# Aggregation of a two-layer graph network on one core: how the denominators are summed and how a third of the mask blocks arrives

**Profiler page.** One profiled execution on the slowest core, in us unless ns is written; L12 is line 12 of the kernel. 1 busy time (PEld: TensorE's weight loads), 2 busy tenths in 40 slices (PEclk: granted clock), 3 DMA queues, 4 the chain that ended last, 5 costly groups with the idle time before them and its releaser, 6 DMA issues. The chain is left out here.

```text
span 5304.0 us, 48231 instructions
## 1 busy us (share of the span) xinstructions
PE 3694.0 (70%) x15080; PEld 1640.7 (31%) x15080; DVE 4034.1 (76%) x6578; ACT 858.6 (16%) x2423; POOL 3212.2 (61%) x3145
## 2 busy tenths in 40 slices
PE   1800246546555517998998599979899798878987
PEld 1300112212221203444443244433334343333433
DVE  4699477666665627888887688879888888879887
ACT  0100010000000006776765100010000100010000
POOL 5200336777777763343333477767777677767777
PEclk9555578778877759999999799989999899989998
DMA  9992364444444419999998444444444444444443
GB/s 368 408 416 108 86 174 163 135 123 140 132 137 129 129 33 200 192 194 191 191 192 166 131 141 141 137 117 148 127 134 135 130 134 128 134 138 136 141 132 99
DMA packets 364045, 846.82 MB, mean 160 GB/s; under 512 B 100487, under 2 KB 178029, under 8 KB 363613
## 3 DMA queue, kind: packets, MB, share of 16 engines
q0 software_dynamic: 140752, 316.84, 27.6%
q1 hardware_dynamic: 173646, 436.97, 23.3%
q10 hardware_dynamic: 49392, 89.94, 5.5%
HBM read 601.13 MB, written 242.36 MB: 159 GB/s over the span
## 5 line engine op out<-in xcount | busy, mean ns | idle before, releaser
L2357 PE MATMUL c_wide<-c_choice,c_parts 128*128 128x512 fp8e4 x8232 | 1878.5, 386 | 289.1 <-DVE c_odd L2442 140.0
L2231 POOL DMA_INDIRECT c_ring<-table,near x1288 | 1293.5, 1004 | 446.0 <-issue 318.2
L2357 PEld LDWEIGHTS c_wide<-c_choice,c_parts 128*128 128x128 bf16 x8232 | 794.4, 99 | 1344.0 <-DVE c_odd L2442 203.4
L2442 DVE TENSOR_TENSOR c_even<-c_even,c_wide 128x1024 f32<-128x1024 f32 x672 | 816.9, 1216 | 6.5 <-DVE c_far L2520 0.9
L2442 DVE TENSOR_TENSOR c_odd<-c_odd,c_wide 128x1024 f32<-128x1024 f32 x644 | 782.9, 1216 | 49.9 <-PE c_wide L2357 47.4
L1514 PE MATMUL a_wide<-a_choice,a_parts 128*128 128x512 fp8e4 (+1 forms) x2058 | 494.6, 391 | 366.7 <-DVE a_hidden L1597 347.4
L1919 PE MATMUL b_agg<-b_mass,b_h_row 128*128 128x512 f32 (+1 forms) x1372 | 591.7, 569 | 162.8 <-DMA b_mass<-masks 162.4
L1880 ACT ACTIVATE b_mass<-b_onehot,mask_r 128x128 f32<-128x128 bf16 x2058 | 625.5, 388 | 259.9 <-DVE b_onehot L1942 259.8
L1393 POOL DMA_INDIRECT a_ring<-table_a,near x430 | 466.6, 1085 | 288.4 <-issue 114.9
L1858 POOL DMA_DIRECT2D b_mass<-masks x343 | 296.6, 865 | 543.3 <-ACT b_mass L1880 525.0
L1400 POOL DMA_INDIRECT masks<-a_value,a_cell x430 | 477.2, 1110 | 131.1 <-issue 130.5
(11 more groups left out here) (337 smaller groups left out, 3163.3 us busy)
## 6 DMA issues: line engine op xcount, KB each, us to landing
c_choice<-chosen SPq DMA_DIRECT2D x196, 896.0 KB
masks<-n_zeros SPq DMA_DIRECT2D x196, 784.0 KB, 7.9
b_mass<-masks POOLq DMA_DIRECT2D x343, 448.0 KB, 7.6
a_pick_row<-picks ACTq DMA_DIRECT2D x343, 256.0 KB
chosen<-a_choice SPq DMA_DIRECT2D x49, 896.0 KB
c_ring<-table,near POOLq DMA_INDIRECT x1288
c_source<-table SPq DMA_DIRECT2D x28, 448.0 KB, 5.6
a_ring<-table_a,near POOLq DMA_INDIRECT x430
```

What stands on the lines that cost most here:

```text
L2231: pool.indirect_dma_start(ring[:, at + j, :], None, table1[layer % 2], bass.IndirectOffsetOnAxis(of_u[:, j:j + 1], 0)).then_inc(landed[n % ...
L2357: last = pe.matmul(wide[q][:, lo_c:hi_c], parts[:, s, part, :], choice[e][:, s % CHUNK, lo_c:hi_c], start=(part == 0), stop=(part == 2))
L2442: dve.tensor_tensor(side[:, :], side[:, :], found, ALU.max).then_inc(taken, 1)
```

**Starting point.**

- median of 3 runs: 5303.2 us (5301.42 to 5311.26)
- span of the profiled execution: 5304.0 us
- aggregation stage in it: about 1996 to 2945 us
- of which the 343 blocks: 1997.7 to 2903.4 us
- PE, DVE, ACT busy over 1996:2905: 810.4, 737.1, 633.2 of 909 us
- granted PE clock, DMA share there: 0.93, 0.98

**Reference program.**

```python
mask = jax.nn.sigmoid(h @ W2 + b2)[:, 0]
seg_sum = jax.ops.segment_sum(mask, row, num_segments=n)
w = mask / (seg_sum[row] + 1e-09)
agg = jax.ops.segment_sum(w[:, None] * xn, row, num_segments=n)
deg = jax.ops.segment_sum(jnp.ones_like(mask), row, num_segments=n)
out_emb = jnp.where((deg > 0)[:, None], 0.5 * x + 0.5 * agg, x)
return jax.nn.relu(out_emb @ Wl + bl)
...
x = x + _L0_gnn_ref(h, ...)
h = jnp.maximum(_layernorm(x, axis=-1), 0.0)
```

**Change tried.** Denominators: `pile` and `heap` go. PE sums all 49 blocks. Four blocks are taken together (`total_bands`, after blocks 3, 7, 11, ..., 47, and block 48 alone): block `u` of the four goes to the group of 32 columns `u % 4` of the array (`tile_position`), with 32 columns of ones as the weights, so the four sums pile up in four bands of 32 rows of `totals`. Block 0 of a range writes all 128 rows with weights that are one in the first 32 columns and zero elsewhere. At the end ACT copies the bands to SBUF (`copy_sums`, at ACT's block 8 of the next range, once PE has done all of the last one), and `total_up` adds the four bands with one more matmul pair.

Masks: blocks with `u % 3 == 2` (`PLAIN`, 16 of 49 in a range) are no longer accumulated by DMA. SP's queue copies them to one of three buffers `spare`, and DVE adds the buffer to the slot, three blocks behind (`add_spare`). A spare is loaded anew when the third one before it is added.

Order: the ring has 16 slots; slots come free in groups of four (`free_by`). `embed` moves to DVE's block 21, `multiply` to PE's block 14, `join` and `finish` to block 34, stores and loads of a range to block 41. At the start DVE sets the weights with seven small memsets.

```diff
-        M_RING = 8
+        M_RING = 16
         SCALED = 6
-        AHEAD = 4
-        FIN_AT = (3, 5, 8, 14)
-        ROWS_AT = 24
+        BANDS, BAND = 4, P // 4
+        SUMS_AT = 8
+        EMBED_AT, JOIN_AT = 21, 34
+        TOTAL_AT, MULTIPLY_AT = 3, 14
+        ROWS_AT = 41
+        FINISH_AT = 41
...
-        PILED = tuple(u for u in range(TILES) if u % 3 != 2)
-        STRAIGHT = tuple(u for u in range(TILES) if u not in PILED)
+        SPARES, ADD_LAG = 3, 3
+        PLAIN = tuple(k for k in range(BLOCKS) if k % TILES % 3 == 2)
...
+        def free_by(k):
+
+            return k // TILES * TILES + min(TILES, (k % TILES // BANDS + 1) * BANDS)
...
                 if k >= M_RING:
-                    eng.wait_ge(multiplied, k - M_RING + 1)
-                    if piled_by(k - M_RING):
-                        eng.wait_ge(piled, piled_by(k - M_RING))
+                    eng.wait_ge(multiplied, free_by(k - M_RING))
...
-                for cb in range(RANGES):
-                    if cb:
+                load_fin(0)
+                for k in range(BLOCKS):
+                    cb, u = k // TILES, k % TILES
+                    if k in PLAIN:
+                        i = PLAIN.index(k)
+                        if i >= SPARES:
+                            sp.wait_ge(spare_added, i - SPARES + 1)
+                        sp.dma_start(spare[i % SPARES][:, :], masks[u * P:(u + 1) * P, cb * RCOLS:(cb + 1) * RCOLS]
+                                     ).then_inc(spare_loaded[i % SPARES], 16)
+                    if cb and u == FINISH_AT:
                         store_fin(cb - 1)
-                    load_fin(cb)
+                        load_fin(cb)
...
+                def copy_sums(cb):
+                    act.wait_ge(multiplied, (cb + 1) * TILES)
+                    if cb:
+                        act.wait_ge(totals_made, cb)
+                    act.copy(band_sums[:, :], totals[cb % 2][:, 0:RCOLS]).then_inc(sums_copied, 1)
...
+                def total_bands(cb, first, count):
+
+                    for lo_c, hi_c in ((0, BANK), (BANK, RCOLS)):
+                        for u in range(first, first + count):
+                            g, e = u % BANDS, (cb * TILES + u) % M_RING
+                            if u == 0:
+                                last = pe.matmul(totals[cb % 2][:, lo_c:hi_c], ones_first[:, :], flat[e][:, lo_c:hi_c],
+                                                 start=True, stop=False)
+                            else:
+                                last = pe.matmul(totals[cb % 2][g * BAND:(g + 1) * BAND, lo_c:hi_c], ones[:, 0:BAND],
+                                                 flat[e][:, lo_c:hi_c], start=False, stop=(u >= TILES - BANDS),
+                                                 tile_position=(0, g * BAND))
+                            if lo_c:
+                                last.then_inc(multiplied, 1)
...
-                    if u in STRAIGHT:
-                        for lo_c, hi_c in ((0, BANK), (BANK, RCOLS)):
-                            last = pe.matmul(totals[cb % 2][:, lo_c:hi_c], ones[:, :], flat[e][:, lo_c:hi_c],
-                                             start=(u == STRAIGHT[0]), stop=(not PILED and u == TILES - 1))
-                    last.then_inc(multiplied, 1)
-                    if cb and u == FIN_AT[0]:
+                        pe.matmul(agg[cb % 2][:, lo_c:hi_c], h_row[:, u, :], flat[e][:, lo_c:hi_c],
+                                  start=(u == 0), stop=(u == TILES - 1))
+                    if u % BANDS == BANDS - 1 or u == TILES - 1:
+                        first = u // BANDS * BANDS
+                        total_bands(cb, first, u + 1 - first)
+                    if cb and u == TOTAL_AT:
                         total_up(cb - 1)
...
+                def add_spare(k):
+                    i = PLAIN.index(k)
+                    dve.wait_ge(weighed_made, k + 1)
+                    dve.wait_ge(rest_weighed, k + 1)
+                    dve.wait_ge(spare_loaded[i % SPARES], (i // SPARES + 1) * 16)
+                    dve.tensor_tensor(flat[k % M_RING], flat[k % M_RING], spare[i % SPARES][:, :], ALU.add
+                                      ).then_inc(spare_added, 1)
...
+                for k in range(BLOCKS):
+                    cb, u = k // TILES, k % TILES
+                    heat(k)
+                    weigh_rest(k)
+                    if k - ADD_LAG in PLAIN:
+                        add_spare(k - ADD_LAG)
+                    if cb and u == EMBED_AT:
                         embed(cb - 1)
-                    if cb and u == FIN_AT[3]:
+                    if cb and u == JOIN_AT:
                         join(cb - 1)
```

More of the change, by code:

```diff
@@ L1755, in gnn @@
             flat = [mass[e][:, :, :].rearrange("p c m -> p (c m)") for e in range(M_RING)]
-            pile = [sb(f"b_pile{e}", [P, RCOLS]) for e in range(2)]
+            band_sums = sb("b_band_sums", [P, RCOLS])
+            ones_first = sb("b_ones_first", [P, P])
+            band_heads = sb("b_band_heads", [P, P])
+            spare = [sb(f"b_spare{i}", [P, RCOLS]) for i in range(SPARES)]
             h_t = [sb(f"b_h_t{e}", [P, RCOLS]) for e in range(2)]
@@ L1777, in gnn @@
             rest_weighed = sem("b_rest_weighed")
-            piled = sem("b_piled")
+            bands_set = sem("b_bands_set")
+            sums_copied = sem("b_sums_copied")
+            spare_loaded = [sem(f"b_spare_loaded{i}") for i in range(SPARES)]
+            spare_added = sem("b_spare_added")
             multiplied = sem("b_multiplied")
@@ L1855, in _ @@
                     cb, u, e = k // TILES, k % TILES, k % M_RING
[L1856 to L1859, removed]
+                    if k not in PLAIN:
+                        pool.wait_ge(weighed_made, k + 1)
+                        pool.wait_ge(rest_weighed, k + 1)
+                        pool.dma_start(flat[e], masks[u * P:(u + 1) * P, cb * RCOLS:(cb + 1) * RCOLS],
+                                       accum_op=ALU.add).then_inc(mass_loaded[e], 16)
                     if cb and ROWS_AT <= u < ROWS_AT + RANGE:
@@ L1882, in _ @@
                     last.then_inc(weighed_made, 1)
-                    if cb and u == FIN_AT[3] + AHEAD:
+                    if cb and u == JOIN_AT:
                         finish(cb - 1)
+                copy_sums(RANGES - 1)
                 finish(RANGES - 1)
@@ L1889, in total_up @@
                 def total_up(cb):
[L1890 to L1896, removed]
+                    pe.wait_ge(sums_copied, cb + 1)
                     for lo_c, hi_c in ((0, BANK), (BANK, RCOLS)):
-                        last = pe.matmul(totals[cb % 2][:, lo_c:hi_c], ones[:, :], pile[cb % 2][:, lo_c:hi_c],
-                                         start=not STRAIGHT, stop=True)
+                        last = pe.matmul(totals[cb % 2][:, lo_c:hi_c], band_heads[:, :], band_sums[:, lo_c:hi_c],
+                                         start=True, stop=True)
                     last.then_inc(totals_made, 1)
+                def total_bands(cb, first, count):
[11 more added lines that the diff above has]
+                                last.then_inc(multiplied, 1)
                 def multiply(cb):
@@ L1910, in _ @@
                 pe.wait_ge(w_loaded, (3 + 5) * 16)
+                pe.wait_ge(bands_set, 3 + BANDS)
                 for k in range(BLOCKS):
@@ L1916, in _ @@
                         pe.wait_ge(joined, cb - 1)
-                    pe.wait_ge(mass_loaded[e], (k // M_RING + 1) * 16)
+                    if k in PLAIN:
+                        pe.wait_ge(spare_added, PLAIN.index(k) + 1)
+                    else:
+                        pe.wait_ge(mass_loaded[e], LAID[k] * 16)
                     for lo_c, hi_c in ((0, BANK), (BANK, RCOLS)):
-                        last = pe.matmul(agg[cb % 2][:, lo_c:hi_c], h_row[:, u, :], flat[e][:, lo_c:hi_c],
-                                         start=(u == 0), stop=(u == TILES - 1))
-                    if u in STRAIGHT:
-                        for lo_c, hi_c in ((0, BANK), (BANK, RCOLS)):
-                            last = pe.matmul(totals[cb % 2][:, lo_c:hi_c], ones[:, :], flat[e][:, lo_c:hi_c],
-                                             start=(u == STRAIGHT[0]), stop=(not PILED and u == TILES - 1))
-                    last.then_inc(multiplied, 1)
-                    if cb and u == FIN_AT[0]:
+                        pe.matmul(agg[cb % 2][:, lo_c:hi_c], h_row[:, u, :], flat[e][:, lo_c:hi_c],
[4 more added lines that the diff above has]
+                    if cb and u == TOTAL_AT:
                         total_up(cb - 1)
-                    if cb and u == FIN_AT[2]:
+                    if cb and u == MULTIPLY_AT:
                         multiply(cb - 1)
```

41 lines of the change are left out of this document (16 added, 25 removed).

**Effect.** The edit saved 1.5% of the run time.

The changed kernel takes 5226.7 us (median of 4 runs, 5223.3 to 5230.3) against 5303.4 (4 runs of the kernel before, 5301.4 to 5311.3). The ratio is 0.985 with a 95% interval of 0.9837 to 0.9864, so it is faster by 77 us. The forecast was 5210 in a range of 5165 to 5260. It is the fastest of the four: its own time is 5223.3 us, 1.7 above its span, and the median lies 3.4 above that.

A forecast was written before the change was run, and what follows sets the result against it. Accumulating DMAs were taken to bound the plain stretches, with PE 16 us behind. Ranges falling from 129.5 to 115.3 us (71.0), plus 10 at the start and 13.9 - 1.1 at the end, gain 94: 5304.0 to 5210 us, range 5165 to 5260.

The forecast's parts named there:

- The size: Whole kernel: 71.0 us from five ranges, 10 at the start, 13.9 at the end, less 1.1, 94 us gained.
- What bounds the kernel before: Plain stretches of a range: accumulating DMAs bound, 2.28 us a block; PE's sum 113.2 of 129.5 us, 16 us slack.
- DMA after: DMA work of a range: 33 accumulated blocks at 2.28 us, 16 plain at 1.30, about 103 us, 121 before.
- the plain copies relieve nothing: Rival on mask blocks: plain copies cost as much as accumulated ones, 120.7 us a range, 5242 us; chance 0.14.
- DMA share below 0.95: Sign to look for in the changed kernel's profile: the DMA engines' share in a range falls below 0.95.
- PE after: PE in a range: own sum 109.7 us, 3.6 waiting for `embed`, 2 waiting for data, beat 115.3 us.
- The change of tiling mode: PE's denominator groups: switching to column groups costs at most 0.14 us; four blocks take 1.64 us.
- The added waits: `copy_sums` holds ACT's block 8 until PE ends the range; eight made blocks, at least 12 us, cover it, costing nothing.
- The start: First range: the first spare queues behind h row loads and DVE stops, yet `total_up` comes 10 us earlier, at 2126.
- Closing cheap: Rival on PE's closing: fuller array keeps its clock, product 5.9 us, no tail or wait, beat 105.6, 5151 us; chance 0.10.
- Slower: Rival on PE's bands: they don't overlap, a group costs 6.0 us instead of 1.64, some 5544 us; chance 0.05.
- Late spares: Rival on SP's queue: spares land late behind store and loads, DVE stops about 10 us a range, 5256 us; chance 0.10.

The follow-up runs named there:

- e1: The changed kernel with no block copied plainly, all 49 of a range accumulated by POOL's queue; ratio 0.9840 to the kernel before.
- e8: The kernel before with three constants changed: M_RING 8 to 16, AHEAD 4 to 12, ROWS_AT 24 to 30; ratio 0.9833 to the kernel before.
- e11: The kernel before with a ring of 16 slots and nothing else changed, AHEAD still 4; ratio 0.9996 to the kernel before.
- e2: The changed kernel with every denominator matmul at full width (128 columns) instead of column groups; ratio 1.0409 to the kernel before.
- e7: The changed kernel with a ring of 12 slots instead of 16; ratio 0.9976 to the kernel before.
- e6: The changed kernel with the product of a range at PE's block 17 instead of 14, in one piece; ratio 0.9788 to the kernel before.
- e4: The changed kernel with the product spread over PE's blocks 14 to 20, one matmul pair after each; ratio 0.9801 to the kernel before.
- e10: The changed kernel with spare loads on ACT's queue, product spread over PE's blocks 16 to 22, `join` at block 38; 5163.6 us, ratio 0.9728 to the kernel before.
- e9: The changed kernel with no block copied plainly and the product spread over PE's blocks 14 to 20; ratio 0.9846 to the kernel before.

**Why the prediction was right, and where it was not.**

- **The size.** 94 us were forecast from the profiled span, 82.4 came. Beats and end are as worked out: 70.8 for 71.0, and 12.9 for 13.9 - 1.1 = 12.8. All that is missing is in the start.
- **What bounds the kernel before: the step that failed.** From "the accumulating DMAs bound the plain stretches", 2.28 us a block, the prediction took the 16 us between PE's sum and the beat for DMA work, which plain copies would relieve. But its own DMA sum was 121, and it made no term of the rest ("the engines stood nearly idle while `embed` held DVE"). That rest is 8.9 us of idle engines in the range looked at: 121 + 9 = 130, the beat. In the plain stretches DMA does hold PE, but it is catching up there. With a full queue (209 GB/s in e1, 210 in e8) a block takes 2.19 us, and all 49 fit into 115. The loss was the idling by AHEAD of 4, as e8 and e11 show, and no block had to leave the accumulating queue. The forecast came out because both views end at PE's sum; for this part that was luck.
- **DMA after.** The plain block was priced well (1.24 for 1.30), but it bought nothing at this beat. The rival "the plain copies relieve nothing" named the right outcome for a wrong reason: the copies do relieve the engines (share 0.96 for 1.07 in e1), only nothing waited for that. It put accumulation at 120.7 us a range where it needs 115, so its case lies on top of the forecast's. DMA share below 0.95 was 0.96.
- **PE after.** 115.3 for 115.34, by errors that cancel. A group costs 7.85 us for four blocks instead of 4 x 1.50 + 1.64 = 7.64, over eleven groups 2.3 us more, and the first group's denominators 3.56 instead of 3.1; the product's tail 3.0 for 2.2; against it the product 9.15 for 9.8, the wait 2.6 for 3.6, and waits for data 0 for 2. As the kernel stands, the column groups save PE nothing: in a range (7.85 - 6.0) x 11 + 3.7 + 1.8 (block 48) = 25.8 us against 24.0 for 16 full-width denominators. (The prediction's "22.7, against 25.5 before" had `total_up` in the 25.5 and not in the 22.7: like with like it is 24.0. Its sums for the beats aren't touched by it.) The groups take the pile off DVE, which wasn't the bound once it was untied.
- **The change of tiling mode.** The rows gave a bound of 0.14 us a group, it is 0.35 (7.85 - 5 x 1.50): the burst's 0.14 above 1.50, and 0.20 in the blocks behind it, which the earlier trace rows couldn't show since other work followed there. The Trainium skill (TensorEngine Tiling, Key Properties) says that such a change drains the engine. The trace fits with that 0.20 us, which between full-width matmuls alone isn't there (6.01 in e2), but it doesn't show a drain as such. The 1.95 us a group that I had estimated from the Trainium skill (TensorE: Matmul & The Clock Gate, Measured speedup vs the span model) is nearer to the 1.85 measured in all than my 1.64; the speedup of 3.07 stands there for four row tiles, not for column groups as here, and the burst by itself took the 1.64.
- **The added waits.** `copy_sums` holds ACT 50.3 us in all and costs PE nothing with 16 entries, as argued. With 12 nearly the whole gain goes (e7); how much of that is the copy and how much the freeing in fours wasn't separated. The cover was named, and its price when it is gone was not.
- **The start: the term that was mis-sized.** 10 us were forecast; the first stretch is 2.9 shorter. DVE's first addition came when worked out (27.4 us after the cast, 27.5 expected), and so did block 2 on PE. Block 6 came at 40.5 instead of 37.8, and each group from there costs 0.20 more. 4.1 us more are that the stage began later, which the change doesn't touch.
- **Closing cheap.** The rival named the right prize: the wait, the slow product and its tail. It put it on a fuller array keeping its clock; in after the clock fell as before. Against the rival stood that "PE came to it from dense work", which overlooked the wait of 2.16 us in the same row. The runs put the slow clock on two things together. With a wait and the product in one piece it comes in every range (after, 10.2 to 13.7 us), with either alone it is shorter or missing (e6 3.4 to 10.2, e4 0 to 6.8), with neither it is gone (e10). The beat goes to 109.57 with the wait gone (e6) and to 106.69 with the product spread too (e10), against its 105.6.
- **Slower** didn't occur. **Late spares** hardly did: past the start DVE waited for two spares in 2020:2815, 4.6 and 1.1 us, both in the last range, and PE for none.
- **Left open.** Why the stage's beginning moves by up to 12 us; the smallest AHEAD that keeps the queue full (4 and 12 alone were tried), and ROWS_AT apart from it; and why the clock stays up behind some of the same waits in e4 and e9 and falls behind the others.

**What to carry to other kernels.**

A queue's share near 1 in a busy stretch says little about the stage: look at what the queue does while its feeder is held by something else, and give it as many orders in advance as that hold lasts. (In after the engines run dry too, with a share of 0.02 in 2159.6:2165.6; there PE hardly waits for a landed block, 0.2 us over six ranges, so it costs nothing.) Before work is moved between units, try the depth constants of the kernel as it is; here three of them held all of the gain that a rewrite brought. A short wait on TensorE ahead of a run of small matmuls was paid more than once here, in the wait and in more time at the slow clock, so place dependent work a few blocks later than its input can be ready, and spread the small matmuls between full ones.

**What the runs showed of the hardware that was not expected.**

- The accumulating queue alone moved 201 GB/s in the kernel before at a share of 1.06, and 209 and 210 GB/s with more blocks waiting, at 1.07 and 1.08 (e1, e8). A share above 1 was not yet the limit.
- Four fp32 denominators in four column groups take 1.64 us against 6.01 at full width, 3.7 times as fast; with the 0.20 us behind them 3.3 times.
- TensorE's granted clock fell to the lower of its levels (1.2 GHz) behind a wait of 2.6 us: by the start of the work behind it in the range of e4 shown, and within 2 us of it in that of after. Full-width matmuls slowed down too (3.28 us for a block instead of 1.50). The lower level lasted 6.8 us in e4 and 13.7 in after. In another range of e4 the same wait had no such effect.
- Without any wait, 14 pairs of narrow matmuls in one piece brought the clock down as well, after 3 to 6 us (e6, all six ranges). The same pairs one by one between full blocks did not: granted clock 1.00 over 107 us (e10).
